# Handing the gathered rows over in thirds of a tile, and a lead of one tile from turn 23 on

### What is the reference?

```python
xn = _layernorm(x)
agg = jax.ops.segment_sum(xn[src], dst, num_segments=6250)   # dst is sorted
h = relu(((1 + eps) * xn + agg) @ W1 + b1)
gnn = h @ W2 + b2
mix = linear_attention(xn)          # q, k, v of 8 heads; one 32x32 state per head, summed over all nodes
x = x + gnn + mix
x = x + moe(_layernorm(x))          # 8 experts of 256x256, each gelu(t @ w1 + b1) @ w2 + b2, two weighted ones per node
```

### What does the change do?

Three things change. The semaphore that tells of gathered rows becomes one for each third of a ring buffer, and TensorE waits at each part of a segment sum for that third alone. TensorE counts each summed part, and both GpSimd (for the ring) and VectorE (for the one-hots) wait for the same third of the tile before last, not for the whole tile. And the lead falls once more, to one tile, at turn 23; in that turn the last tile (48) is summed at the places of "agg late" and no longer at those of "agg soon".

```diff
-        s_gath = [sem("rows_gathered0"), sem("rows_gathered1")]
+        s_gath = [[sem(f"rows_gathered{u}_{part}") for part in range(CUTS)] for u in range(2)]
...
-        c_xa, c_agg, c_h = count("own_xn_loaded", 16), count("segment_summed", 2), count("h_ready", 2)
+        c_xa, c_cut, c_h = count("own_xn_loaded", 16), count("segment_part_summed", 2 * CUTS), count("h_ready", 2)
...
-        PHASES = ((8, 4), (16, 3), (STEPS + 1, 2))
+        PHASES = ((8, 4), (16, 3), (23, 2), (STEPS + 1, 1))
...
-                    sp.wait_ge(s_gath[u], r * (16 * J))
-                    sp.sem_inc(s_gate, 1)
+                    for part in range(CUTS):
+                        sp.wait_ge(s_gath[u][part], r * (16 * JC))
+                        sp.sem_inc(s_gate, 1)
...
-                if not (isinstance(r, int) and r == 0):
-
-                    pool.wait_ge(c_agg.sem, tile - 1)
-                    if not isinstance(r, int):
-                        pool.sem_inc(s_grant, 1)
-                for j in range(J):
-                    gather(u, j, s_gath[u])
+                for part in range(CUTS):
+                    if not (isinstance(r, int) and r == 0):
+
+                        pool.wait_ge(c_cut.sem, (tile - 2) * CUTS + (part + 1))
+                        if not isinstance(r, int):
+                            pool.sem_inc(s_grant, 1)
+                    for j in range(part * JC, (part + 1) * JC):
+                        gather(u, j, s_gath[u][part])
...
                         c_h.wait(pe, s, i)
-                        pe.wait_ge(s_gath[i], s * (16 * J) + 16 * J)
+                    pe.wait_ge(s_gath[i][part], s * (16 * JC) + 16 * JC)
                     c_hot.wait(pe, s, i * CUTS + part + 1)
                     for j in range(part * JC, (part + 1) * JC):
                         last = chunk_sum(i, j)
-                    if part == CUTS - 1:
-                        last.then_inc(c_agg.sem, 1)
+                    last.then_inc(c_cut.sem, 1)
...
-                        c_agg.wait(dve, s, i - 1)
+                    c_cut.wait(dve, s, (i - 2) * CUTS + part + 1)
                     onehots(i, part * JC, JC).then_inc(c_hot.sem, 1)
...
-                    c_agg.wait(dve, s, i + 1)
+                    c_cut.wait(dve, s, (i + 1) * CUTS)
```

### Where does the old version spend its time?

How to read it: one execution, slowest core, us unless ns; L and a number is a source line. 1 busy time by engine, 2 the same in 40 slices (tenths; PEclk the granted TensorE clock), 3 DMA queues, 4 the chain that set the end, 5 groups by cost and what they waited for, 6 DMA issues and landing times.

```text
span 1325.0 us, 27013 instructions
## 1 busy us (share of the span) xinstructions
PE 1160.6 (88%) x8398; PEld 1017.0 (77%) x8398; DVE 965.5 (73%) x3368; ACT 697.8 (53%) x1445; POOL 869.4 (66%) x932
## 2 busy tenths in 40 slices
PE   0079995889899898999999989989999899889998
PEld 0067774678789777998789778879897779778898
DVE  7866565686678678788787777777887777778672
ACT  2756562454555455465555454556555645455462
POOL 3367774777777777766777777777577777777000
PEclk9999997899899999999999999999999999999996
DMA  8575643444443444443444444444334444444000
GB/s 259 176 253 178 207 129 92 122 130 122 136 130 113 138 136 122 120 131 113 121 132 129 139 121 131 129 128 129 108 114 139 137 123 120 137 129 123 15 12 12
DMA packets 110048, 170.01 MB, mean 128 GB/s; under 512 B 31481, under 2 KB 81399, under 8 KB 109942
## 3 DMA queue, kind: packets, MB, share of 16 engines
q0 software_dynamic: 42400, 115.71, 29.6%
q10 hardware_dynamic: 32240, 30.37, 7.4%
q1 hardware_dynamic: 35302, 22.70, 5.7%
HBM read 149.51 MB, written 19.20 MB: 127 GB/s over the span
## 4 chain that ended last, share of the span: by engine, by line
PE 54%; POOL 21%; issue 11%; DVE 8%; DMA 4%; ACT 1%; SPq 0%; ACTq 0%; POOLq 0%; DVEq 0%
POOL ring L676 21%; PE bank L1012 18%; PE bank L999 15%; PE bank L933 10%; PE bank L966 4%; PE bank L1025 2%; DMA ring<-table_scratch,idx_stage 2%; PE bank L1125 2%; PE bank L976 1%; DVE onehot L1350 1%; PE bank L1093 1%; DMA lx<-in_x 1%; DVE lstat L1285 1%; DVE ring L1309 1%; PE bank L953 1%
## 5 line engine op out<-in xcount | busy, mean ns | idle before, releaser
L676 POOL DMA_INDIRECT ring<-table_scratch,idx_stage x882 | 845.5, 959 | 328.2 <-issue 286.7
L999 PE MATMUL bank<-tokT,we 128*128 128x256 f32 (+1 forms) x2400 | 326.2, 288 | 0.1
L1012 PE MATMUL bank<-we,wkv 128*128 128x256 f32 (+1 forms) x2352 | 324.2, 290 | 0.6 <-DVE area L1474 0.6
L1012 PEld LDWEIGHTS bank<-we,wkv 128*128 128x128 f32 (+1 forms) x2352 | 299.9, 193 | 7.0 <-issue 0.9
L999 PEld LDWEIGHTS bank<-tokT,we 128*128 128x128 f32 x2400 | 302.1, 192 | 3.9 <-issue 1.0
L933 PE MATMUL bank<-ring,onehot 128*128 128x512 f16 x882 | 230.6, 408 | 50.1 <-DMA ring<-table_scratch,idx_stage 40.1
L822 ACT ACTIVATE bank<-bank,be 128x256 f32<-128x256 f32 (+1 forms) x400 | 159.9, 440 | 200.1 <-PE bank L999 198.8
L1462 DVE SCALAR_TENSOR_TENSOR area<-bank,comb,area 128x256 f32<-128x256 f32 (+1 forms) x392 | 171.3, 478 | 41.0 <-PE bank L1012 36.4
L933 PEld LDWEIGHTS bank<-ring,onehot 128*128 128x128 f16 x882 | 85.7, 103 | 147.0 <-issue 58.6
L1350 DVE TENSOR_SCALAR onehot<-iota_h,dst_rel 128x128 f16<-128x128 f16 x882 | 154.4, 280 | 3.5
L1421 DVE TENSOR_TENSOR wkv<-bank,wkv 128x512 fp32r<-128x512 f32 (+1 forms) x200 | 133.1, 670 | 24.4 <-ACT wkv L829 23.4
(11 more groups left out here) (156 smaller groups left out, 1467.3 us busy)
## 6 DMA issues: line engine op xcount, KB each, us to landing
ring<-table_scratch,idx_stage POOLq DMA_INDIRECT x882
area<-xn_scratch ACTq DMA_DIRECT2D x48, 256.0 KB
table_scratch<-ring SPq DMA_DIRECT2D x12, 512.0 KB, 2.9
xn_scratch<-lx SPq DMA_DIRECT2D x6, 1024.0 KB, 5.6
area<-in_x ACTq DMA_DIRECT2D x24, 256.0 KB
out<-area ACTq DMA_DIRECT2D x24, 256.0 KB
lx<-in_x SPq DMA_DIRECT2D x5, 1024.0 KB, 13.9
stage_w<-in_we ACTq DMA_DIRECT2D x16, 256.0 KB, 3.4
```

Of the source, the lines that this page charges most:

```text
L676: pool.indirect_dma_start(out=ring[:, u, j, :].bitcast(F32), out_offset=None, in_=table_d.bitcast(F32), in_offset=bass.IndirectOffsetOnAxi ...
L999: last = pe.matmul(tokens(halves(bank_), s)[:, half], weight[:, wp, k, half * P:(half + 1) * P], tokens(act_parts[:, ap], s)[:, k], start= ...
L1012: last = pe.matmul(halves(bank_)[0:r, t, :], act_parts[:, ap, k, t * P:t * P + r], weight[:, wp, k, :], start=n == 0, stop=n == len(pairs) ...
```

### What were the times without the change?

| what | value |
| --- | --- |
| median of 3 runs | 1324.72 us (1323.26 to 1325.62) |
| the profiled execution's own time | 1327.05 us |
| its span | 1325.0 us |
| TensorE matmuls busy | 1160.6 us (88%) |
| GpSimd busy | 869.4 us (66%), of it 845.5 us in the 882 gathers |
| VectorE busy | 965.5 us (73%) |
| ScalarE busy | 697.8 us (53%) |
| TensorE idle just before the segment-sum matmuls (L933) | 50.1 us |

### Did it help?

Run time went down by 3.4%.

| | median | from to |
| --- | --- | --- |
| before, beside the runs of after | 1323.99 us (4 runs) | 1322.35 to 1325.62 us |
| after | 1278.66 us (4 runs) | 1278.04 to 1279.38 us |

The ratio is 0.9658, with a 95% interval of 0.9641 to 0.9675: 45.3 us less. The profiled execution of after took 1278.88 us, its span is 1277.0 us, 48.0 us less than the span before.

A forecast was written before the change was run, and what follows sets the result against it. GpSimd's gathers set the pace in most turns; 15 us (falls of the lead), 8 us (where turns begin) and 13 us (tail) sum to 36 us, capped near 41 us, perhaps 1 us taken back: 1288 us, range 1274 to 1308 us.

The forecast's parts named there:

- the 1 us taken back: Added waits and increments of GpSimd and TensorE: they take back perhaps 1 us of the gain.
- The gathers set the pace: Most of the 25 turns: GpSimd's gathers, 1.25 us each, set the pace, not TensorE; two tiles take 45 us a turn.
- Most of the two stalls where the lead falls go, 15 of 21 us: GpSimd's waits for TensorE at the falls of the lead, 11.1 and 10.0 us: 15 of 21 us go.
- 8 of the 16.4 us go where the turns begin: GpSimd's wait for TensorE where the turns begin, 16.4 us: some 8 us of it go.
- TensorE can run up to 13.7 us closer behind the gathers: Segment sums: first and third part lie 13.7 us apart, so TensorE can run up to that much earlier against the gathers.
- Turn 23 no longer stops 5.06 us: Tail: TensorE no longer stops 5.06 us in turn 23 for tile 48; part of the tail's 13 us.
- The tail, forecast at 13 us: Turn 23 without its 5.06 us stop, turn 22 ending up to 10 us earlier against the gathers: about 13 us together.
- TensorE's own waits, 36 us and the 5.06 us, cap the gain near 41 us: TensorE's waits for gathers cap the gain near 41 us, for without them TensorE sets the pace.
- the way to a slower kernel: Added semaphore instructions, four a tile, lengthen GpSimd's issue beyond the stalls' gain, no phase gained: 1330 us; slower by over 0.2%: 0.05.

### Why was the prediction right, and where its sum was short?

The prediction was 1288 us in a range of 1274 to 1308 us; the kernel takes 1278.7 us, 45.3 us less where 36 were summed (36 less the 1 us taken back gives 1289.7, not 1288). The main cause of the gain is the hand-over in thirds, of the gathered rows to TensorE and of the summed thirds back to GpSimd and VectorE. With it alone, and the lead as before, the trace reached the last combine weights 31.6 us earlier than before, of 39.2 to 42.2 us for the whole change; with the new lead alone it was 4.9 us. Both directions of the hand-over count: with the sums waiting for whole tiles again the kernel took 1295.5 us (5.8 us of its trace's loss is the last stretch, below), with the refill after whole tiles 1291.8 us.

The medians give another split, 1283.8 us with the thirds alone and 1313.7 with the lead alone beside 1323.5 before, but they mix in the last stretch of the kernel, which took from 20.4 to 30.7 us in the eight traces. The traces split into three stretches, which keep the causes apart (us; the third runs from the transposition of the last combine weights to the end; a refill is the reuse of a summed buffer for the next rows or one-hots):

| kernel | last gather starts | from there to the last combine weights | from there to the end |
| --- | --- | --- | --- |
| before | 1223.1 | 71.2 | 30.7 |
| the lead alone | 1222.8 | 66.6 | 20.4 |
| thirds alone, old lead | 1201.1 | 61.6 | 20.5 |
| after, but sums wait for whole tiles | 1199.2 | 64.8 | 30.7 |
| after, but refill after whole tiles | 1208.7 | 55.8 | 24.8 |
| after, but one-hots after whole tiles | 1202.4 | 57.1 | 30.7 |
| after, two traces | 1196.3, 1199.2 | 55.8, 55.8 | 24.9, 20.4 |

- *The gathers set the pace: right.* 40 gathers in 50 us in both kernels, 1.25 us each. The end of the gathers moves only with GpSimd's waits: these fell by 30.5 us (41.2 to 10.7), the gathers' own busy and issue time grew by 4.2 us, and the last gather starts 26.8 us earlier. A second trace of the kernel after has 28.0 us and 23.9 us. The Trainium skill, "Perfetto Trace Analysis", section "DMA Instruction — SWDGE (GPSIMD)", says that the time shown for such a DMA ends when its descriptors are written, not when the data has moved. The trace of the kernel before agrees: the last gather is shown from 1223.10 to 1224.06 us, and the sum that waits for it starts at 1227.50 us, out of an idle time of 5.06 us. What a gather takes to land is not in these profiles.
- *Most of the two stalls where the lead falls go, 15 of 21 us: right, but more.* 20.2 of 21.1 us went. Either half of the hand-over does it: with the refill in thirds and the sums waiting for whole tiles 2.9 us were left, with the sums in thirds and the refill after whole tiles 2.5 us.
- *8 of the 16.4 us go where the turns begin: right,* 7.9 us in one trace and 5.9 in the other (8.5 and 10.5 us were left). That is the refill's work: with the refill after whole tiles the stall was 16.5 us, with the sums waiting for whole tiles 8.2 us. So in the kernel after the refill sets when the gathers end: taking its thirds away moves the last gather by 9.5 to 12.4 us, taking the sums' thirds away moves it by no more than the kernel after varies by itself. But it isn't the refill alone that takes the stalls away: with the refill after whole tiles the sums' thirds still had the last gather 14.4 us earlier than before (1208.7 against 1223.1 us).
- *TensorE can run up to 13.7 us closer behind the gathers: the mechanism is right, the size is 9.0 us* (55.8 to 64.8 us in the table when the sums wait for whole tiles). The step took the distance from the first to the third part of a sum. The second part, which follows the first at once, binds: it needs 12 gathers, so what is gained is the time of the last six, 6 x 1.25 = 7.5 us, and a little more. The trace after shows it: all eight stops at the sums there stand before a second part, this one of 4.18 us, with none before the first (TensorE, start, duration):

```profile
504.59 1.47 PE L935 MATMUL bank<-ring,onehot 128*128 128x512 f16 x6
505.90 0.38 PE L1055 MATMUL bank<-ident,comb 128*72 128x128 f32 x2
510.46 2.74 PE L935 MATMUL bank<-ring,onehot 128*128 128x512 f16 x6 [4.18 <-DMA ring<-table_scratch,idx_stage]
```

- *Turn 23 no longer stops 5.06 us: right.* The lead alone shortens the middle column by 4.6 us, and its part on top of the thirds by 5.8 us. The tail, forecast at 13 us, gave 15.4 us up to the last combine weights.
- *TensorE's own waits, 36 us and the 5.06 us, cap the gain near 41 us: this step failed in its mechanism.* Up to the last combine weights the gain was 42.2 and 39.2 us in the two traces, as large as the cap, though 19.5 and 21.3 us of the waits before the sums were left. In the trace compared, these waits fell by 30.6 us (50.1 to 19.5), and the sums' 882 matmuls took another 10.0 us less (230.6 to 220.6). A wait costs more than its length where the clock falls with it. Before, six of these matmuls took 2.57 us right after the stop of 5.06 us, and six took 1.46 us later in the turn; the 10 us ahead of the stop were granted 1.00, the 10 us with it 0.88, the next 10 us, without a stop, 0.94:

```profile
1210.00:1220.00 10.00, 10.00 (x78) 8.58 (x77) 8.48 (x34) 4.68 (x10) 7.56 (x9) 1.00 0.35 104
1220.00:1230.00 10.00, 4.94 (x28) 3.26 (x28) 5.41 (x23) 5.55 (x11) 3.14 (x4) 0.88 0.30 98
1230.00:1240.00 10.00, 10.00 (x77) 8.94 (x76) 3.90 (x9) 4.77 (x9) 0.00 (x0) 0.94 0.08 26
```

  (The third figure from the end is the granted clock.) Not every stop does so. After, six matmuls behind the stop of 4.18 us took 2.74 us (above), and six behind one of 3.04 us, at 851.24 us, took 1.47 us. The Trainium skill, "TensorE: Matmul & The Clock Gate", section "Part 1: The HAM clock gate", says that TensorE's clock is at half by default, with two levels, 1.2 and 2.4 GHz. The trace agrees in the two levels, 0.50 and 1.00 in the windows of the last turn.
- *Not in the sum at all: the last stretch,* 30.7 us before and 24.9 us after in the two traces compared, 5.8 of the 48.0 us of span. It isn't the change's: the kernel after had 24.9 us in one trace and 20.4 in another, by how long TensorE ran at 0.50 in it. Without it the change is worth 39 to 42 us in the traces, nearer the 36 that were summed. So some of the 45.3 us measured is likely luck.
- *The added semaphore instructions cost perhaps 1 us; the way to a slower kernel, that they would lengthen GpSimd's issue beyond the gain:* it did not happen. The gathers' busy and issue time together grew by 4.2 us for all 882 in both traces of the kernel after, and by 7.8 us with the thirds alone; how much of that is the semaphores' was not shown.

What stays open: the share of the one-hots' thirds. With the one-hots alone built only after the whole tile before last was summed, the kernel took 1283.8 us, with times from 1277.3 to 1292.1, which doesn't tell it from the kernel after.

### What carries over to other kernels?

Where a slow producer feeds a consumer that works in parts through two buffers, hand over in the size of the consumer's parts, in both directions: the early start lets the consumer follow more closely, by the time that it takes to produce what its first parts in a row don't need, and the early refill keeps the producer from stalling where the consumer's rhythm changes. Price the two by different rows: the producer's idle time that the consumer ends, and the distance between the last production and the consumer's end. And split the trace at fixed marks of the program before crediting a change with a difference of a few microseconds.

### What did the runs show of the hardware?

The last turn's low clock is a draw of each execution. The same work, from the last combine weights to the end, took one of three lengths in the eight traces, 20.4 or 20.5, 24.8 or 24.9, and 30.7 us, and the kernel after had two of them. In the traces where the clock fell, it fell to 0.50 within 5 us after a stop of only 0.20 or 0.21 us that all eight have; in the trace of after it lasted for about 10 us, before for about 25 us. Thirteen executions of the kernel before, on one occasion, fell into two groups: six of 1315.9 to 1317.5 us with a mean granted clock of 0.968 to 0.972, and seven of 1323.5 to 1328.7 us with 0.958 to 0.967. That this draw is the reason is likely and was not shown.

One thing cost nothing visible: at the turn from one tile to the next GpSimd's pause between two gathers was 0.30 us before, the same as between any two, though two waits lie there.
